# Graph transformer: pair loops placed on instruction-block boundaries, and another order of work at the start of each layer

**Trace summary.** One profiled execution on the slowest core, in us unless ns is written; L12 is line 12 of the kernel. 1 busy time (PEld: TensorE's weight loads), 2 busy tenths in 40 slices (PEclk: granted clock), 3 DMA queues, 4 the chain that ended last, 5 costly groups with the idle time before them and its releaser, 6 DMA issues. The chain is left out here.

```text
span 2919.9 us, 60586 instructions
## 1 busy us (share of the span) xinstructions
PE 2519.9 (86%) x19214; PEld 2071.7 (71%) x19214; DVE 2440.2 (84%) x5506; ACT 2004.3 (69%) x4100; POOL 202.0 (7%) x482
## 2 busy tenths in 40 slices
PE   3888888868588888888882999999999998999998
PEld 2555555557466666666662899979997887979997
DVE  9999999844699999999987788878887876878887
ACT  7666666721478888788882677767777666767775
POOL 1000000000000000000000111101110111101110
PEclk9999999988689998999896999999999999999999
DMA  2233233374132336333310433323332333323332
GB/s 53 102 129 116 96 135 116 120 259 153 47 114 108 111 111 181 126 111 111 111 67 11 163 146 137 132 96 135 146 137 91 137 133 111 132 93 136 146 136 89
DMA packets 86713, 349.40 MB, mean 120 GB/s; under 512 B 47273, under 2 KB 59361, under 8 KB 59616
## 3 DMA queue, kind: packets, MB, share of 16 engines
q1 hardware_dynamic: 86469, 346.34, 33.5%
HBM read 279.61 MB, written 65.67 MB: 118 GB/s over the span
## 5 line engine op out<-in xcount | busy, mean ns | idle before, releaser
L1960 ACT ACTIVATE awcol<-aturned 125x500 fp32r<-125x500 f32 (+2 forms) x652 | 372.9, 572 | 304.6 <-PE aturned L1841 301.6
L2070 DVE TENSOR_TENSOR awcol<-aturned,awcol 125x500 fp32r<-125x500 f32 (+2 forms) x652 | 427.1, 655 | 105.9 <-ACT awcol L1960 102.9
L1853 PE MATMUL asum<-awcol,vals_high 125*128 125x500 f32 (+1 forms) x1300 | 474.8, 385 | 18.4 <-DVE awcol L2070 18.1
L1404 PE MATMUL gturned<-ident,grow 125*125 125x125 f32 x2500 | 411.6, 306 | 3.8 <-ACT grow L1314 3.8
L1853 PE MATMUL asum<-awcol,vals_low 125*128 125x256 f32 x1300 | 404.9, 320 | 0.0
L1404 PEld LDWEIGHTS gturned<-ident,grow 125*125 125x125 f32 x2500 | 333.9, 205 | 83.0 <-issue 77.9
L1241 DVE CUSTOM_DVE_ANT_0 grow<-grow,bias 125x3125 f32<-125x3125 f32 x100 | 341.7, 3417 | 25.1 <-DMA bias<-bias_dram 10.1
L1232 DVE SCALAR_TENSOR_TENSOR grow<-line,a_dst 125x3125 f32<-125x3125 f32 x100 | 347.6, 3476 | 11.1 <-PE gturned L1404 10.8
L1314 ACT ACTIVATE grow<-grow,neg 125x3125 f32<-125x3125 f32 x100 | 290.4, 2904 | 90.6 <-DVE neg L1244 90.5
L1354 PE MATMUL gparts<-gwcol,h_mem 125*32 125x125 f32 x5000 | 246.9, 293 | 101.6 <-ACT gwcol L1327 101.6
L1327 ACT ACTIVATE gwcol<-gturned 125x1000 f32<-125x1000 f32 x300 | 281.7, 1001 | 17.3 <-PE gturned L1404 17.1
(11 more groups left out here) (318 smaller groups left out, 4944.7 us busy)
## 6 DMA issues: line engine op xcount, KB each, us to landing
abias<-bias_dram SPq DMA_DIRECT2D x100, 1562.5 KB, 6.6
bias<-bias_dram SPq DMA_DIRECT2D x50, 1562.5 KB, 6.6
bias_dram<-lnrow SPq DMA_DIRECT2D x25, 1562.5 KB, 5.2
counts_dram<-pair SPq DMA_DIRECT2D x13, 1562.5 KB, 6.5
pair<-counts_dram SPq DMA_DIRECT2D x13, 1562.5 KB, 15.7
line<-lines_dram SPq DMA_DIRECT2D x4, 1367.2 KB
fixed<-kp SPq DMA_DIRECT2D x250, 4.0 KB, 1.7
agg<-counts_dram SPq DMA_DIRECT2D x2, 1367.2 KB
```

Of the source, the lines that this page charges most:

```text
L1404: last = pe.transpose(bank[q % RING][:, j // 4, j % 4 * T:(j % 4 + 1) * T], row[n % RING][:, t * T:(t + 1) * T], ident[0:T, 0:T])
L1853: last = pe.matmul(sum_ps[e][:, 0:n_cols], left[:, t, :], buffer[:, j * wide:j * wide + n_cols], start=(t == 0 and n == 0), stop=(t == NT ...
L1960: act.activation(operand(P, e, u, 0), turned(P, e, u), ACT.Copy).then_inc(high_copied, 1)
L2070: dve.tensor_tensor(operand(P, e, u, 1), turned(P, e, u), operand(P, e, u, 0).bitcast(FP32), ALU.subtract).then_inc(low_made, 1)
```

**Timings so far.**

| what | value |
|---|---|
| time, median of three | 2923.54 us |
| profiled execution, its own time | 2921.69 us |
| its span | 2919.9 us |
| TensorE matmul busy | 2519.9 us (86%) |
| VectorE busy | 2440.2 us (84%) |
| ScalarE busy | 2004.3 us (69%) |
| chain that ended last: TensorE | 40% of the span |
| chain: issue (no wait that the profile shows) | 2% |

**Reference program.**

```python
h = x @ Wn + bn
for l in range(4):
    Q = h @ WQ[l] + bQ[l]
    K = h @ WK[l] + bK[l]
    V = h @ WV[l] + bV[l]
    scores = jnp.sum(Q[dst] * K[src], axis=-1) * scale
    seg_max = jax.ops.segment_max(scores, dst, num_segments=n)
    e = jnp.exp(scores - seg_max[dst])
    seg_sum = jax.ops.segment_sum(e, dst, num_segments=n)
    messages = jax.ops.segment_sum((e / seg_sum[dst])[:, None] * V[src], dst, num_segments=n)
    out = messages @ WO[l] + bO[l]
    h = _layernorm(h + out, ln_g[l], ln_b[l])
return h @ Wout + bout
```

**Patch.** Two things are changed. First, each engine's pair loop is now opened with a slot for its head: the first instruction of the loop is loaded at slot 0 of a block of 256 instructions, the unit in which instructions are fetched, and the code ahead of the loop branches over the padding. Second, at the start of a layer TensorE makes the single block's scores first, then the other six chunks of queries, then all value rows, then the three first chunks of the pair's scores. ScalarE reads a chunk of queries ahead of each exponential, where it read all of them before the first, and VectorE takes the value rows ahead of the pair's maxima.

```diff
-            with eng.Fori(0, (LAST_PAIR - 4) // 2) as i:
+            with nc.Fori(0, (LAST_PAIR - 4) // 2, engines=[eng.engine], head_slot={eng.engine: 0}) as i:
                 step(2 * i + 2, 0)
                 step(2 * i + 3, 1)
...
-        def first(act_on, then=AHEAD):
-            for c in range(NC):
-                act_on(0, 0, 1, c)
-            for c in range(then):
-                act_on(1, 1, 0, c)
...
+                    for c in range(NC):
+                        scores(0, 0, 1, c)
                     for c in range(1, NC):
                         queries(l, c)
-                    for c in range(NC):
-                        scores(0, 0, 1, c)
+                    pe_rows(pe, banks, f"v{l}", [cols], [w[:, 2, :]])
                     for c in range(AHEAD):
                         scores(1, 1, 0, c)
-                    pe_rows(pe, banks, f"v{l}", [cols], [w[:, 2, :]])
                     over_pairs(pe, step)
...
-                    for c in range(1, NC):
-                        queries(l, c)
                     for c in range(NC):
+                        if c + 1 < NC:
+                            queries(l, c + 1)
                         exponential(0, 0, 1, c)
...
-                    first(maximum)
+                    for c in range(NC):
+                        maximum(0, 0, 1, c)
                     values(l)
+                    for c in range(AHEAD):
+                        maximum(1, 1, 0, c)
                     over_pairs(dve, step)
```

**Forecast.** The prediction took TensorE to set the pace inside the pair loop, with the third layer's branch stalls all on the path. Its sum was 2923.5 - 24.4 + 2 + 1 = 2902 us, range 2893 to 2913.

**Outcome.** Faster: a run takes 0.51% less time than it did.

The changed kernel takes 2911.13 us (median of five runs, 2906.32 to 2915.2) against 2923.54 us: a ratio of 0.9949 with a 95% interval of 0.9931 to 0.9967, 12.4 us less. The profiled execution took 2907.06 us, its span is 2905.3 us.

What follows compares the result with a forecast made beforehand.

Steps and rivals of the forecast that it cites:

- main term: Third layer's pair loop: with every head at slot 0, three VectorE branch stalls go, 3 x 8.12 = 24.4 us removed.
- one of its smaller terms, +1 us: Start of each layer: the new order costs from 0.5 us less to 1 us more, about +1 us over four layers.
- The feared opposite: Loop branches: slot 0 itself stalls, all four layers pay 3 x 8.12 us, about 2997 us; slower by over 0.3%: 0.05.
- The picture behind that term: Third layer's loop branch: head a few instructions ahead of a block's end, both blocks refetched; 6.11 and 2.37 us pass.
- the overlap: Layer start: ScalarE's exponentials start some 4 us earlier, against about 3.2 us of query reads and 2.26 us of moved scores.
- An allowance of 0.5 us a layer: Loop entry: skipping the padding may cost a taken branch per engine and layer, about 0.5 us each layer, +2 us summed.

**Why the prediction was right about the stall and wrong about the new order.**

The prediction was 2902 us (range 2893 to 2913) and faster; the kernel took 2911.13 us. Its main term was right, and one of its smaller terms, +1 us, measured about +10 us. That the time still lies inside the range, near its upper end, is owed to the width of the range and not to that term.

**What made the kernel faster.** VectorE's pair loop in the third layer lost about 8 us at each of its three taken branches (8.12, 7.92 and 7.68 us over an undisturbed round). The placement of VectorE's loop head ends that: with this head alone at slot 0, and all else as before, the third layer's loop stretch fell from 257.36 to 233.64 us, and the kernel took 2899.08 us, less than with the whole change. The forecast of 3 x 8.12 = 24.4 us for this term stands beside a measured 23.7 us. The feared opposite, that slot 0 is itself a place where the branch stalls and the kernel takes 2997 us, did not come: no loop of VectorE with its head there stalled.

**The picture behind that term was only partly right.** The prediction said that the head happened to stand a few instructions ahead of the end of a fetched block, and that both blocks are brought in again at each taken branch. With only the new order of work and the stall left in place, three instructions, the first of the loop, were indeed issued between its 6.06 us and its 2.11 us. And instructions are brought in again: one of the profile's instruction queues shows 20 transfers in the third layer's loop stretch before, and 6 with VectorE's head placed. But nearness to the block's end is not what made the branch stall: with VectorE's head at slot 236, 20 instructions ahead of the end, no branch stalled (2912.1 us). With 26 more instructions in the same loop at the same slot every taken branch stalled by about 6 us, in all four layers, and the kernel took 2990.72 us; with the longer loop at slot 0 none did, 2914.32 us. The body has 262 instructions in the layers behind the first. Three instructions ahead of an end it lies in three blocks of 256 (253 + 262 = 515, two blocks end at 512), at slot 236 in two (498), lengthened to 288 at slot 236 in three again (524). So a taken branch stalls when its body lies in three blocks. I read this as the head's block no longer being held when the branch is taken, and the queue bears it out: 22 transfers in each layer's loop stretch with the longer loop at slot 236, 6 or 7 with it at slot 0. The Trainium skill, page "Advanced Engine Details and Errata", section "ISA Cache", gives the sequencers a cache of two lines of 256 instructions each, larger on TensorE. The trace agrees: two blocks run without a stall, three cost 6 us a branch, and TensorE's loop, with 297 matmuls and as many weight loads a round, shows no stall at its taken branches. The second stall, 2.1 to 2.4 us, came only where three instructions stood ahead of the block's end, not where 20 did; that those 20 give the next block time to arrive is argued, not tried.

**The term that was mis-sized: the new order at the start of a layer.** The prediction took it for near zero, +1 us over four layers. Layers two to four start in 41.50 us with the old order and the heads placed, and in 44.0 to 44.3 us with both changes, the first layer in 39.8 us where it had 37.2: about 2.6 us each, some 10 us in all. The new order alone took 2935.23 us, a ratio of 1.0033 to the kernel before (1.0019 to 1.0047), and the heads alone 2904.17 us where both changes took 2911.13 us.

The step that failed is the overlap. The prediction reasoned on ScalarE: the exponentials start some 4 us earlier, which pays for the query reads between them and for the pair's scores behind the value rows. It took the 4 us from layer two, whose start had lost about 2 us to a lower clock; in the fourth layer the exponentials start only 2.6 us earlier (18.1 us into the layer, 20.7 us before), and with the reads between them they last 7.1 us instead of 4.6 us, so nothing is left to pay with. It is TensorE that sets the pace there. In the old order the profile shows one wait of 0.25 us between its first query matmul and the first turn of tiles, so an earlier start had no gap to fill. In the new order TensorE waits 1.20 us for the first queries, which ScalarE and GpSimd make ready. Its value rows go through the PSUM banks that ScalarE empties of queries between the exponentials; groups of them start 0.05 us after such a read ends, and they take 6.29 us instead of 5.46 us. So the single block's scores begin 11.8 us into the layer instead of 15.1 us, yet the value rows end at 27.2 us where they ended at 27.5 us. The 2.26 us of the pair's scores were once made ahead of the value rows; now they follow, and the first turn of tiles starts 2.07 us later, about what the wait and the slower value rows add up to. With two more query chunks ahead of the scores the wait for the first queries was gone, but TensorE waited 0.88 and 0.36 us for ScalarE's reads instead, and the starts stayed at 44.1 to 44.6 us. That the reads between the exponentials set the pace is thus read from two traces; no run took them out of the new order.

**A wait that the prediction did not see.** The bias of the pair's second block is loaded once the pair's first maximum is read. That maximum moved behind the value rows, so the load was issued 29.1 us into layer two instead of 23.7 us, and the chain followed it for 6.6 us. Its price is far smaller than its share of the chain: with the load released one maximum earlier the starts were 43.1 to 43.2 us, about 1 us less, and the transformer took 3.6 us less. In the time of the whole kernel, 2911.09 us, that was not visible.

**The loop entry.** An allowance of 0.5 us a layer, 2 us in all, was made for the branch over the padding. Measured were 0.70 to 0.95 us in layers two to four and nothing in the first, 2.5 us in all, and none of it with VectorE's head alone.

**The sum.** In the profiled executions the starts give +8.1 us, since layer two had lost about 2 us to a lower clock before, and the loops -23.7 + 2.5 us; with 0.4 us less at the end of layer two the transformer is 13.5 us shorter, beside 12.4 us in the medians.

**What to carry to other kernels.**

A loop that is a little longer than one fetch block (262 instructions here) stalled by 6 to 8 us at each taken branch or not at all, by where the code ahead of it happened to put it: look for "issue" right behind a loop's branch in one of several like stages and for a queue of instructions that moves more in it than in the others (20 transfers against 6), and place the head of that engine alone, so that the body lies in two blocks. When an order of work is turned round, follow what is released by the moved work, here a load tied to the first maximum and PSUM banks emptied in a fixed order, and price each by a run, since a transfer that stands in the chain with 6.6 us cost 1 us.

**What the runs showed of the hardware that was not expected.**

A forward branch over padding is not free for TensorE: with its head placed, it waited 0.59 to 0.99 us for nothing but issue at the loop entries that the chains show, in layers two to four; the loops there are 0.7 to 1.25 us longer wherever its head is placed. ScalarE's head was placed in the same runs, so that the entry belongs to TensorE is read from the chain. The Trainium skill, page "Advanced Engine Details and Errata", section "Control Flow Timing", states about 51 ns for a branch that is always taken. What is measured here holds the branch and whatever it brings in, and is over ten times that.

At the start of layer two TensorE ran for a few microseconds at the 1.2 GHz level in the kernel before and with the new order alone, and in no other trace: there the mean granted clock of the start was 0.96 and 0.93, else 1.00. The chain of the kernel before shows the same two key matmuls in layer two and in layer four:

```profile
1939.40 1.25 PE aturned L1793 x2
...
2597.26 0.63 PE aturned L1793 x2
```

TensorE had waited 1.41 us for VectorE just ahead in both traces; in the other starts of layers two to four that wait lasted 1.07 to 1.32 us, and the clock did not fall. Whether the longer wait decides it stays open.
